# First layer of a four-layer graph network: a group's weighted sums by rows and in two chains, its attention dots on TensorE, and five of its 18 gathered columns fetched by matmuls

**Profiler page.** The page is one execution under the profiler, slowest core; times in us unless marked ns, Lnnn a source line. Parts: engine busy times, 40 slices in busy tenths (PEclk is TensorE's granted clock), DMA queues, the critical chain, the costliest instruction groups (busy, mean ns, idle before and its releaser), DMA issues.

```text
span 3727.5 us, 48586 instructions
## 1 busy us (share of the span) xinstructions
PE 1935.1 (52%) x12759; PEld 1357.4 (36%) x12759; DVE 2658.3 (71%) x4886; ACT 1467.7 (39%) x3308; POOL 2676.3 (72%) x2616
## 2 busy tenths in 40 slices
PE   1000000000002488888875799999982577777773
PEld 1000000000002355555554577666651344554452
DVE  6487778777876588888886455555554588888886
ACT  1233333333333178888776143334331122222222
POOL 7777777777774377777772577777775777777774
PEclk9999999999999699999996699999995788888885
DMA  7133333333322145555554222222221222222221
GB/s 204 30 117 104 103 103 111 104 104 100 107 91 73 35 164 178 176 191 190 180 176 170 61 79 78 77 76 77 77 75 34 53 70 76 75 74 72 75 72 34
DMA packets 173134, 376.83 MB, mean 101 GB/s; under 512 B 83175, under 2 KB 100366, under 8 KB 161349
## 3 DMA queue, kind: packets, MB, share of 16 engines
q1 hardware_dynamic: 60932, 170.28, 12.9%
q0 software_dynamic: 92624, 96.64, 12.7%
q10 hardware_dynamic: 19440, 108.67, 7.4%
HBM read 155.60 MB, written 219.59 MB: 101 GB/s over the span
## 4 chain that ended last, share of the span: by engine, by line
POOL 55%; issue 25%; DVE 10%; PE 5%; DMA 3%; ACT 1%; DVEq 1%; POOLq 0%; SPq 0%; ACTq 0%
POOL ring_big L552 50%; PE ps L827 4%; POOL rows_big L592 3%; DVE rows_big L1272 3%; POOL er_edges L563 2%; DVE ring_big L1094 1%; DMA rows_big<-dst_rows,bound_i 1%; DVE wz L1072 1%; DMA run_tab<-rows_big 1%; DVE rows_big L1250 1%; DVEq L79 1%; DMA idx<-in_src 0%; ACT rows_big L646 0%; DMA rows_big<-run_tab,end_i 0%; ACT rows_big L672 0%
## 5 line engine op out<-in xcount | busy, mean ns | idle before, releaser
L552 POOL DMA_INDIRECT ring_big<-x_tab,idx x1620 | 1653.2, 1021 | 581.8 <-issue 491.6
L827 PE MATMUL ps<-gauss,rows_big 125*128 125x320 bf16 x8100 | 1202.2, 313 | 306.3 <-DVE rows_big L1072 277.4
L827 PEld LDWEIGHTS ps<-gauss,rows_big 125*128 125x128 bf16 x8100 | 820.6, 102 | 687.6 <-DVE ring_big L1094 252.3
L552 POOL DMA_INDIRECT ring_big<-in_x,idx x810 | 801.7, 990 | 249.1 <-issue 246.7
L646 ACT COPY rows_big<-dec_run 128x1170 f32<-128x1170 f32 (+1 forms) x180 | 444.9, 2472 | 1120.6 <-DVE dec_run L1202 1119.9
L839 PE MATMUL ps<-diag,ones 128*128 128x256 f32 (+1 forms) x4 | 2.0, 608 | 1156.7 <-DVEq L1347 1156.7
L827 PE MATMUL ps<-er_mx,wz 125*128 125x320 bf16 x3240 | 478.3, 312 | 152.7 <-DVE wz L1072 148.7
L672 ACT ACTIVATE rows_big<-ring_big,gauss 128x64 f32<-128x64 f32 x1944 | 468.0, 334 | 155.1 <-DMA run_tab<-rows_big 111.3
L827 PEld LDWEIGHTS ps<-er_mx,wz 125*128 125x128 bf16 x3240 | 327.1, 102 | 303.8 <-DVE ring_big L1094 133.4
L1094 DVE COPY_PREDICATED ring_big<-mask,ps 128x192 f32<-128x192 uint8 (+2 forms) x1080 | 399.3, 370 | 41.7 <-DVE ring_big L1093 0.5
L839 PEld LDWEIGHTS ps<-diag,ones 128*128 128x128 f32 x4 | 1.0, 311 | 1157.1 <-DVEq L1347 1157.1
(11 more groups left out here) (249 smaller groups left out, 1730.6 us busy)
## 6 DMA issues: line engine op xcount, KB each, us to landing
run_tab<-rows_big SPq DMA_DIRECT2D x36, 2304.0 KB, 8.8
run_tab<-rows_big ACTq DMA_DIRECT2D x45, 1188.0 KB, 4.4
run_tab<-rows_big ACTq DMA_DIRECT2D x45, 594.0 KB, 3.1
rows_big<-in_edge_attr SPq DMA_DIRECT2D x45, 576.0 KB, 3.7
ring_big<-x_tab,idx POOLq DMA_INDIRECT x1620
run_tab<-rows_big ACTq DMA_DIRECT2D x45, 576.0 KB, 2.9
run_tab<-dec_run SPq DMA_DIRECT2D x9, 2304.0 KB
ring_big<-in_x,idx POOLq DMA_INDIRECT x810
```

The costliest lines, as they stand in the source:

```text
L552: nc.gpsimd.indirect_dma_start(ring[:, s, j, 0:D], None, x_tab[l], bass.IndirectOffsetOnAxis(ap=idx[:, s, j:j + 1], axis=0)).then_inc(gath ...
L827: last = nc.tensor.matmul(ps[:, BANK0[l][q] + c - c0, 0:NB * D], hot(l, s)[:, a, c * P:(c + 1) * P], split(l)[:, t, a * NB:(a + 1) * NB, : ...
```

**Starting point.**

| what | value |
| --- | --- |
| time, median of 3 runs | 3723.37 us |
| the profiled execution's own time | 3729.29 us |
| its span | 3727.5 us |
| busy: PE, DVE, ACT, POOL | 52%, 71%, 39%, 72% of the span |
| first layer's loop, roughly 240 to 1090 us: busy PE, DVE, ACT, POOL | 0, 667, 285, 648 us of 850 |
| second layer's loop, roughly 1220 to 2080 us: busy PE, DVE, ACT, POOL | 639, 671, 602, 577 us of 860 |
| share of POOL's indirect DMAs in the chain that ended last | 50% (line 552, fetches of source rows) |

**Reference program.**

```python
x = _layernorm(x + _L0_gnn_ref(x, edge_attr_64, ...), axis=-1)
x = _layernorm(x + _L1_gnn_ref(x, edge_attr_3, ...), axis=-1)
x = _layernorm(x + _L2_gnn_ref(x, deg_isqrt[:, None], ...), axis=-1)
x = _layernorm(x + _L3_gnn_ref(x, edge_index, ...), axis=-1)

def _L0_gnn_ref(atom, bond, W, attn_l, attn_r, bn_gamma, bn_beta, src, dst):
    h_edge = ((atom[src] + bond) @ W).reshape(-1, H, D)      # H = 2, D = 64
    h_node = (atom @ W).reshape(-1, H, D)
    el = jnp.einsum('ehd,hd->eh', h_edge, attn_l)
    er = jnp.einsum('nhd,hd->nh', h_node, attn_r)
    s = el + er[dst]
    s = jnp.where(s > 0, s, NEG_SLOPE * s)
    smax = jax.ops.segment_max(s, dst, num_segments=N)
    ex = jnp.exp(s - smax[dst])
    denom = jax.ops.segment_sum(ex, dst, num_segments=N)
    alpha = ex / denom[dst]
    ft = jax.ops.segment_sum(h_edge * alpha[..., None], dst, num_segments=N)
    h = ft.mean(axis=1)
    ...
```

**Change tried.** In the first layer TensorE now fetches five of the 18 columns (C[0] is 5 instead of 0), so GpSimd fetches 13. After VectorE has added the bond rows, TensorE transposes the group by nine transposes into PSUM, ScalarE copies these to SBUF in three pieces, and nine small matmuls give the attention dots of both heads, which VectorE reads from PSUM. ScalarE multiplies each row by its weight, for each head and column, and VectorE sums the rows in two interleaved chains of 18 operations on 65 elements, with the picks and the one-hot tiles between them. SyncE stores the rows, instead of ScalarE. The feature split, the one-hot tiles of four groups and the fills of three now stand before the loop. Layers 2 to 4 keep their work.

The core of the diff:

```diff
@@ -45,7 +45,7 @@
 CORRW = [132, 64, 64, 66]
 CH = [65, 64, 64, 65]
 CHUNKS = [(0, 6), (6, 13), (13, 19), (19, 25)]
-C = [0, 6, 7, 5]
+C = [5, 6, 7, 5]
 CM = max(C)
...
@@ -54,8 +54,11 @@
 HR = 3
 FILL0 = 8
 SOFT = (0, 3)
-BANK0 = [None, (0, 4), (0, 4), (0, 3)]
+ROWS = (0, 1)
+BANK0 = [(0, 3), (0, 4), (0, 4), (0, 3)]
 ROW_SLOT = [0, 1, 2, 0, 1]
+READ0 = 4
+TURN0 = 3
 SLOT_BEFORE = [(-1, 3), (-1, 4), (-1, 2), (0, 0), (0, 1)]
 JB = 9
 DRING = 5
...
@@ -403,9 +435,9 @@
                                  attr64.rearrange("(p j) f -> p (j f)", j=J)[:, bass.ds(g * (G * D), G * D)]
                                  ).then_inc(bond_loaded[s], 16)
 
-            def store_rows1(g, s):
-                sp.wait_ge(scanned[1], g + 2)
-                sp.dma_start(run_store(1, g), row_slot1(s)).then_inc(row_stored[s], 16)
+            def store_rows(l, g, s):
+                sp.wait_ge(scanned[l], 2 * g + 3 if l == 0 else g + 2)
+                sp.dma_start(run_store(l, g), (row_slot0, row_slot1)[l](s)).then_inc(row_stored[l][s], 16)
 
             def load_srow(l, g, s):
 
...
@@ -660,18 +697,50 @@
                                place[:, :, bass.ds(g, 1), CM - C[l]:CM].rearrange("p b a c -> p b (a c)")
                                ).then_inc(mask_ready[l], 1)
 
+            def wait_slot(l, it, s):
+
+                before, of = SLOT_BEFORE[s]
+                act.wait_ge(row_stored[l][of], it * 16 + 16 * (before + 2))
+
+            def weigh_rows(it, s):
+
+                g = it * U + s
+                rows = row_slot0(s)
+                act.wait_ge(logits_ready[0], g + 1)
+                nc.scalar.activation(wexp[:, s, :, :, :], wexp_in[:, s, :, :, :], ACT.Exp).then_inc(w_ready[0], 1)
+                before, of = SLOT_BEFORE[s]
+                wait_slot(0, it, s)
+                act.wait_ge(row_read, g + (READ0 + 2 + U * before + of - s))
+                act.wait_ge(w_ready[0], g + 1)
+                heads = rows.rearrange("p j (h c) -> p h j c", h=2)
+                nc.scalar.copy(heads[:, :, :, D:D + 1], wexp[:, s, 0, :, :].rearrange("p h (j a) -> p h j a", a=1))
+                nc.scalar.copy(heads[:, :, :, D + 1:D + 2],
+                               mxv[:, :, bass.ds(g * G + 1, G)].rearrange("p h (j a) -> p h j a", a=1))
+                for h in range(2):
+                    for j in range(G):
+                        ins = nc.scalar.activation(rows[:, j, h * 66:h * 66 + D], ring64[:, s, j, :], ACT.Copy,
+                                                   scale=wexp[:, s, 0, h, j:j + 1])
+                    if h == 0 and (not isinstance(g, int) or g + 1 < NG):
+                        copy_turned(g + 1)
+                ins.then_inc(mult_ready[0], 1)
+
+            def copy_turned(g):
+
+                for b in range(3):
+                    act.wait_ge(turned, g * 3 + (b + 1))
+                    nc.scalar.copy(turned_x[:, b * 6 * D:(b + 1) * 6 * D], turn_ps(b)).then_inc(turn_copied, 1)
+
...
@@ -812,24 +886,53 @@
             for l in range(4):
                 units, ch, w = UNITS[l], CH[l], CORRW[l]
                 stride = ROWW[l] // units
...
+                def turn_and_dot(it, s):
+
+                    g = it * U + s
+                    pe.wait_ge(bond_added, g + 1)
+                    pe.wait_ge(turn_copied, g * 3 + TURN0)
+                    for b in range(3):
+                        for c in range(3):
+                            j = 6 * b + 2 * c
+                            last = nc.tensor.transpose(turn_ps(b)[:, c * P:(c + 1) * P], ring64[:, s, j:j + 2, :].rearrange("p j f -> p (j f)"),
+                                                       ident[:, :])
+                        last.then_inc(turned, 1)
+                    for b in range(3):
+                        pe.wait_ge(turn_copied, g * 3 + (TURN0 + b + 1))
+                        for c in range(3 * b, 3 * b + 3):
+                            last = nc.tensor.matmul(dots_ps[:, 4 * c:4 * c + 4], turned_x[:, c * P:(c + 1) * P],
+                                                    pair_vec[:, :], start=True, stop=True)
+                    last.then_inc(dots_ready, 1)
+
+                if l == 0:
+                    fetch(0, 0)
+                    fetch(0, 1)
+                    with nc.tensor.Fori(0, IT - 1) as it:
+                        for s in range(U):
+                            turn_and_dot(it, s)
+                            fetch(*later(it, s, 2))
+                    for s in range(U):
+                        turn_and_dot(IT - 1, s)
+                        fetch(*later(IT - 1, s, 2))
+                else:
                     with nc.tensor.Fori(0, IT) as it:
                         for s in range(U):
...
@@ -1142,22 +1250,32 @@
                 link(ins)
                 v.sem_inc(scanned[l], 1)
 
+            def add_bond(it, s):
+
+                g = it * U + s
+                if isinstance(g, int) and g >= NG:
+                    return
+                dve.wait_ge(gathered[s], it * (16 * GP[0]) + rows_in(0))
+                dve.wait_ge(filled[0], fills(g, 1))
+                dve.wait_ge(bond_loaded[s], it * 16 + 16)
+                v.tensor_tensor(ring64[:, s, :, :], ring64[:, s, :, :],
+                                bond[:, s, :].rearrange("p (j f) -> p j f", j=G), ALU.add).then_inc(bond_added, 1)
+
             def logits(l, g, it, s):
 
                 heads = UNITS[l]
-                dve.wait_ge(gathered[s], it * (16 * GP[l]) + rows_in(l))
-                if l == 3:
+                if l == 0:
+                    dve.wait_ge(dots_ready, g + 1)
+                    dots = dots_ps.rearrange("p (j h) -> p h j", h=2)
+                else:
+                    dve.wait_ge(gathered[s], it * (16 * GP[l]) + rows_in(l))
                     dve.wait_ge(filled[l], fills(g, 1))
-                if l == 0:
-                    dve.wait_ge(bond_loaded[s], it * 16 + 16)
-                    link(v.tensor_tensor(ring[:, s, :, 0:D], ring[:, s, :, 0:D],
-                                         bond[:, s, :].rearrange("p (j f) -> p j f", j=G), ALU.add))
-                for h in range(heads):
-                    ins = v.tensor_tensor(prod[:, h, :, :], ring[:, s, :, 0:D],
-                                          vecs_ps(l)[:, h:h + 1, :].broadcast_to([P, G, D]), ALU.mult)
-                link(ins)
-                link(v.tensor_reduce(dot[:, 0:heads, :], prod[:, 0:heads, :, :], AX, ALU.add))
-                link(v.tensor_tensor(dot[:, 0:heads, :], dot[:, 0:heads, :], er[:, 0:heads, bass.ds(g * G, G)], ALU.add))
+                    link(v.tensor_tensor(prod[:, 0:1, :, :], ring[:, s:s + 1, :, 0:D],
+                                         vecs_ps(l)[:, 0:1, :].broadcast_to([P, G, D])
+                                         .rearrange("p (a j) f -> p a j f", a=1), ALU.mult))
+                    dots = dot[:, 0:1, :]
+                    link(v.tensor_reduce(dots, prod[:, 0:1, :, :], AX, ALU.add))
+                link(v.tensor_tensor(dot[:, 0:heads, :], dots, er[:, 0:heads, bass.ds(g * G, G)], ALU.add))
                 link(v.scalar_tensor_tensor(logit[:, 0:heads, :], dot[:, 0:heads, :], SLOPE, dot[:, 0:heads, :],
                                             ALU.mult, ALU.max))
                 for h in range(heads):
...
@@ -1206,36 +1324,111 @@
                         keep_last(k - 1)
                 link(keep_last(units - 1))
 
-            def loop_soft(l):
-                a, f = (7, 3) if l == 0 else (6, 11)
+            def sum_first(it, s):
+
+                g = it * U + s
+                fills_three = not isinstance(g, int) or g + 3 < NG
+                hot_four = not isinstance(g, int) or g + 4 < NG
+                it4, s4 = later(it, s, 4)
+                s3 = (s + 3) % U
+                rows, back = row_slot0(s), row_slot0((s - 1) % U)
+                if hot_four:
+                    wait_hot(0, it4, s4)
+                if fills_three:
+                    wait_fill(0, g + 3, 0)
+                dve.wait_ge(mult_ready[0], g + 1)
+                v.sem_inc(slot_free[0], 1)
+                summed, picked = [None, None], None
+                for j in range(G):
+                    for h in range(2):
+                        c0, c1 = h * 66, h * 66 + 65
+                        if j == 0:
+                            dve.wait_ge(scanned[0], 2 * g + 1)
+                        else:
+                            step.need(summed[h])
+                        ins = v.scalar_tensor_tensor(rows[:, j, c0:c1], back[:, G - 1, c0:c1] if j == 0 else rows[:, j - 1, c0:c1],
+                                                     wexp[:, s, 1, h, j:j + 1], rows[:, j, c0:c1], ALU.mult, ALU.add)
+                        if j < G - 1:
+                            summed[h] = step.mark(ins)
+                        else:
+                            ins.then_inc(scanned[0], 1)
+                    if j == 1:
+                        v.sem_inc(row_read, 1)
```

(160 more changed lines are left out.)

110 lines of the change are left out of this document (70 added, 40 removed).

**Forecast.** The prediction took TensorE and GpSimd, nearly together, to limit the changed first layer at 18.0 us a group. 45 groups times 5.0 us saved, 225 us, less about 35 us took 3723 to about 3535 us, range 3475 to 3620.

**Outcome.** The edit saved 6.7% of the run time.

The kernel after takes 3472.34 us (median of 4, 3469.15 to 3474.09) against 3721.86 us for the kernel before on the same chip: a ratio of 0.9328 (95% interval 0.9311 to 0.9344), 249.5 us less.

What follows compares the result with a forecast made beforehand.

Steps and rivals of the forecast that it cites:

- GpSimd as the limit, 1.28 to 1.36 us a fetch: First layer's loop: GpSimd's 13 indirect DMAs were to need 16.6 to 17.7 us a group, against 23.0 us for 18.
- TensorE as the second limit, 17 to 18 us in series: First layer's loop: TensorE's matmuls, transposes, dots and waits for ScalarE's copies were to take 17 to 18 us a group.
- the period of 18.0 us: First layer's loop: expected time per group, limited by TensorE and GpSimd nearly together, saving 5.0 us in each of 45 groups.
- VectorE and ScalarE behind both: First layer's loop, per group: VectorE was put at about 15 to 16 us, ScalarE at 12 to 15 us.
- A loss of 35 us around the loop: Outside the first layer's loop: about 35 us for split, first tiles and fetches, longer drain and partly hidden prefetched gathers.
- The longer drain that was feared: End of the first layer: more work behind the last gather, part of the 35 us, with no size of its own.
- The sum again: Whole kernel: 45 groups times 5.0 us saved, 225 us, less about 35 us, giving 190 us gained.
- The way to the other side: First layer's loop closes through too few slots, in series at about 24 us a group: about 3800 us; chance of slower 0.05.

**Why the prediction was right in its direction and too small in its gain.**

**The main cause.** The first layer is bound by GpSimd's indirect DMAs, before and after the change, and the change removes five of 18 in each group. With those five issued once more into spare memory and all the rest of the change in place, the kernel took 3714.61 us against 3711.82 before, a ratio of 1.0007 (0.9997 to 1.0016), where the change gives 0.9328; that run issued them again in 40 of the 45 groups. With 16 fetches a group the ratio is 0.9702. So the gain comes from the fetches, and the rest of the change adds nothing to it.

**GpSimd as the limit, 1.28 to 1.36 us a fetch: right.** The layer's fetches came every 1.34 us after the change, the only idle time on GpSimd was "issue", and 13 of them made 17.4 us, inside the 16.6 to 17.7 us put down for GpSimd.

**TensorE as the second limit, 17 to 18 us in series: wrong.** This is the first term that failed. The prediction added 11 us of fetch matmuls, 4.5 us of transposes and dots, and 1 to 2 us of waits for ScalarE's copies. That is 16.5 to 17.5 us and not the 17 to 18 us that it wrote, and the period of 18.0 us that it expected lies above its own terms for either engine. The terms were sized too high as well: with only eight fetches a group, so that GpSimd no longer held it up, the loop closed at 15.15 us a group, of which the fetch matmuls took 11.0 us, transposes and dots 3.5, and the waits for ScalarE's copies 0.8. And TensorE did not hold up the changed kernel at all: with a third of the fetch matmuls the pace stayed as it was (374 fetches in 500 us against 373). The period should have been GpSimd's own 17.4 us: 0.6 us in each of 43 groups, 26 us of the missed gain.

**VectorE and ScalarE behind both: right.** VectorE was put at 15 to 16 us a group and was busy for 13.6, ScalarE at 12 to 15 and was busy for 10.6. One operation of the chain on 65 elements took 278 ns where 200 to 240 were estimated, but two of them overlap, so 36 take 7.1 us when nothing stands between them.

**A loss of 35 us around the loop: wrong, and the larger error.** The split, the first one-hot tiles, the first matmul fetches and fills were charged in full. They run on VectorE and TensorE while GpSimd still works through its early fetches; in the trace of the kernel after, the chain through that work ends in an index load at 248 us, just as GpSimd needs it, and GpSimd waits for nothing else from 146 us to the layer's end. There was no room left, but nothing was lost either. The 10 fetches saved before group 2 brought 8.8 us, where the sum had 10 for two groups. The drain did not grow either: from the last source fetch to the fetch of the nodes' last rows it took 34.3 us where it had been 41.4, because its chain now goes through one group's 36 rows on ScalarE (8.6 us) and two groups' sums (7.1 us each), where before it went through one group's products and reduction (5.2 us) and two groups' weighing (4.4 us each), scans (2.7 each) and copies to rows (4.9 each). Instead of 35 us lost, the start and the end gave 15.6 us (8.8 and 6.8). The longer drain that was feared comes only where GpSimd is not the limit: with eight fetches a group the end grew by 29.8 us.

**The sum again.** 241.7 us in 43 groups (5.6 us each, not 5.0), 8.8 us at the start, 6.8 us at the end, less 1.9 us elsewhere, is 255.4 us in the profiled spans; 249.5 us in the medians. The forecast had 225 - 35 = 190.

**Where a part of the gain is given back.** 215 fetches fewer at 1.282 us would be 275.7 us. Each remaining one costs 0.061 us more, 34 us in all. The cause is VectorE's work in the new sum loop: without its one-hot tiles a fetch took 995 ns, without its picks 988, against 1039 with both and 977 before the change. In all of these kernels about one fetch in a group also waits for VectorE's add of the bond rows; without those the means are 959, 963, 1004 and 946 ns. How the work in the sum loop slows a fetch stays open. The prediction had this in its range for a fetch but not as a term with a cause.

**The way to the other side did not come.** A closed loop in series at 24 us a group was the risk named; the closed loop measured, with the fetches cut to eight, is 15.15 us.

**What to carry to other kernels.**

If one engine never waits before and after a change, the gain is the number of its instructions saved times their spacing, less what the rest of the change makes each remaining one dearer (here 275.7 us less 34). Preparatory work on other engines cost nothing here, because that engine was still busy: charge start-up work only where the limiting engine's queue would run dry. The period is that of the slowest engine or closed chain alone: a chain that comes to 15.15 us adds nothing to an engine that needs 17.4. To test which part of a mixed change pays, put the saved instructions back with nothing depending on their data and keep everything else.

**What the runs showed of the hardware.**

- An indirect DMA on GpSimd is not a fixed cost. Its mean was 958 to 1039 ns in these loops, with the same 128 rows of 64 f32 values; 0.94 us beside no VectorE work and 1.06 us beside sums, one-hot tiles and picks together.
- An indirect DMA that started while VectorE added two tiles of 128x1152 f32 from SBUF (1.36 us) ended 0.81 to 0.82 us after the add, whether it had started 0.1 or 1.2 us into it: up to 2.07 us for one that takes 0.94 us beside no VectorE work. Beside VectorE's scans of 1,235 elements, with one input in SBUF and one in PSUM, it took 0.95 us in the kernel before.
- TensorE's granted clock was lower where it had less to do: a mean of 0.64 with 25 fetch matmuls a group, 0.89 with 75, 0.95 when the loop ran at 15.15 us. These are means over stretches in which the clock changed between its two levels, 1.2 and 2.4 GHz. A fetch matmul took a mean of 413 ns in the first, 323 and 311 in the others, so TensorE's busy time fell by 26% (436 to 321 us of 500) where its matmuls fell by 49% (2948 to 1494).
